# Splitting the expert choice into parts, moving the scatters, and reordering the first loads in a one-core attention and mixture-of-experts kernel

## The chip, the cores and the metric

The kernel runs on one core of a Trainium2 chip. The metric is the time of one execution on the device in microseconds (us), as the median of several runs. A profiled execution gives a span (first to last instruction) and the trace.

## The reference, cut to what matters

The input x holds 16 batches of 128 rows of 128 numbers; ctx_1024 has the same shape. The reference computes two residual blocks:

```python
eh = gelu(ln(ctx @ hist_W + hist_b))                      # per batch: 128 rows x 256
aw = softmax(gelu(eh @ ctx_W1 + b1) @ ctx_W2 + b2)        # one weight per context row
cc = sum(eh * aw)                                         # one vector per batch
kernels = softmax(gelu(ln(cc @ kg_W1 + b)) @ kg_W2 + b)   # 16 heads x 3x3 taps per batch
attn = conv3x3(causal(q k^T), kernels), masked            # q, k, v from layernorm(x)
x = x + tanh(g_xattn) * (softmax(attn) @ v) @ proj_W + proj_b
xt = layernorm(x)
probs = softmax(xt @ gate_w + gate_b)                     # 32 experts, the best 2 are taken
# each expert keeps the first C = 154 rows that chose it, in row order
x = x + tanh(g_ffn) * sum of the 2 chosen experts' gelu(xt @ w1 + b1) @ w2 + b2, weighted
```

So every row must pick two experts, and its place in an expert's list depends on the counts of all rows ahead of it.

## The kernel before, in words

Five engines run hand-written queues, and every dependence is a semaphore: an engine stands still at a wait, and all that is behind the wait in its queue stands with it. The program has these stages.

**Head.** SyncE issues the loads of ctx (four pieces of four batches, L394), then x in two pieces (L396), then 23 constants (L400), masks, zeros and expert weights. ScalarE issues the context weights histw and histb (L750) and seven more. TensorE waits at the start for both histw and histb (semaphore `ld_first`) and for the first ctx piece; it multiplies each batch into one of four PSUM banks (L1313). VectorE adds histb from the bank (L1021), takes row statistics (L1025) and normalises. Later VectorE takes the statistics of x (L1058).

**Causal loop.** `run_causal` has 16 turns b, one for each batch, of four quarter steps hg = 0 to 3, and a drain of 7 turns (b = 16 to 22). The engines run the same steps, shifted. In each quarter step TensorE makes a block of scores in PSUM (L1236, L1237), VectorE takes the row maxima (L956) and their minimum with the band's (L959), ScalarE takes exponentials (L722), TensorE transposes (L1243) and multiplies by the values (L1256). In quarter 2 ScalarE also empties the bank of the output (L741), on which TensorE's L1256 of quarter 3 waits. VectorE also scales queries with the taps (L920, L922). GpSimd multiplies queries and keys for the next turn (L588, L592). Behind attention, a batch goes through projection, residual (L946), row statistics (L493, L498), a power of GpSimd (L470), normalisation (L502), a transpose, and the gate's logits (L510).

**Choice, place, scatter.** The 16 batches form six groups (`GROUPS`): two of four batches, four of two. `choose(dve, g, k)` takes the best (k = 0) or second best (k = 1) expert of a whole group on VectorE, a chain of 5 to 7 instructions, each of which waits for the one before (L527 to L546). Table `CHOICE` names the turn in which a k is done, always in quarter 1, between L498 and the next L956. Running counts are added by GpSimd (L488) for groups 0 to 3 and by VectorE (L551) for groups 4 and 5 (`LONG`). TensorE turns counts into places (L578, L579), VectorE's `place` (L566 to L571) makes row indices, at the turn and quarter in `PLACE`, and GpSimd's indirect DMAs (L481) scatter the rows of batch n, two DMAs a batch, at the turn in `SCATTER`.

**Experts.** When all scatters have landed, SyncE loads tiles of 128 rows (L438), TensorE transposes them (L1304) into bank 6, VectorE copies each out (L1136), and 32 experts run on TensorE (L1417, L1425). A last stage gathers and adds.

## Time and profile before

| what | value |
|---|---|
| median of 3 runs (lowest, highest) | 392.06 us (391.56, 395.09) |
| the profiled execution | 392.22 us |
| its span | 390.4 us |
| TensorE busy | 308.2 us, 79% of the span |
| VectorE busy | 256.2 us, 66% |
| ScalarE busy | 213.3 us, 55% |
| GpSimd busy | 174.4 us, 45% |
| mean granted TensorE clock | 0.892 of full |

The profiled execution lasted 1.8 us more than its span, and lies 0.16 us above the median. A busy share is a mean over stages in which different engines set the pace; each stage must be looked at alone. In the trace the head lies from 0 to about 75 us, the loop's 16 turns from 75.7 to about 255 us, its drain and the last scatters up to 287 us, the experts from 290 to 372 us.

### The profile page before, as it was taken

What the parts mean: (1) busy time and instruction counts of PE and PEld (TensorE: products, weight loads), DVE (VectorE), ACT (ScalarE), POOL (GpSimd) and SP (SyncE); (2) the same over time, 40 slices, a digit from 0 to 9 for tenths busy, and PEclk for the clock granted to TensorE, in tenths of its full rate; (3) what the DMA queues carried; (4) which work ended last, traced back from release to release, by engine and by line L of the source; (5) the groups of instructions that cost most, each with busy time, mean ns of one, the idle gap of its engine ahead of it and who ended that gap; (6) DMA issues with size and microseconds to landing.
All of it is one profiled execution on the core that took longest, in us unless ns stands there. A gap on an engine that the chain in (4) does not pass through costs nothing.

```text
span 390.4 us, 7845 instructions
## 1 busy us (share of the span) xinstructions
PE 308.2 (79%) x2169; PEld 226.1 (58%) x2169; DVE 256.2 (66%) x946; ACT 213.3 (55%) x672; POOL 174.4 (45%) x331
## 2 busy tenths in 40 slices
PE   2749889799999999897988879952119999999900
PEld 1528646565656666465655556531009999999900
DVE  0999755677778888966989767775512444444337
ACT  1048664588878888755876658730014555555500
POOL 4025500534345555523586464776630555544520
PEclk9969896999999999988999889975558999999965
DMA  7897864365543212112221220111124989894137
GB/s 210 202 321 255 277 243 122 112 193 170 168 130 88 62 50 64 32 40 64 63 56 41 67 74 9 34 30 35 36 77 108 314 261 315 272 317 141 42 122 221
DMA packets 61542, 53.09 MB, mean 136 GB/s; under 512 B 8159, under 2 KB 50063, under 8 KB 61327
## 3 DMA queue, kind: packets, MB, share of 16 engines
q1 hardware_dynamic: 56814, 46.70, 39.7%
q0 software_dynamic: 2304, 4.74, 3.6%
q10 hardware_dynamic: 2384, 1.18, 1.1%
q8 instruction: 17, 0.28, 0.3%
q14 instruction: 23, 0.19, 0.2%
HBM read 34.63 MB, written 16.81 MB: 132 GB/s over the span
## 4 chain that ended last, share of the span: by engine, by line
PE 51%; DVE 16%; ACT 9%; POOL 7%; DMA 7%; issue 6%; SPq 2%; DVEq 0%; ACTq 0%; POOLq 0%
PE bank L1425 9%; PE bank L1417 9%; PE bank L1237 8%; PE bank L1304 5%; POOL xs_d L481 4%; DVE room L956 4%; ACT p L722 3%; PE bank L1256 3%; PE bank L1236 2%; PE bank L1243 2%; PE bank L1327 2%; ACT room L704 2%; PE bank L1345 2%; PE bank L1286 2%; DMA histb<-in_histb 2%
## 5 line engine op out<-in xcount | busy, mean ns | idle before, releaser
L722 ACT ACTIVATE p<-bank,room 128x128 f32<-128x128 f32 x256 | 73.1, 371 | 16.0 <-DVE room L959 14.6
L1237 PE MATMUL bank<-eh_all,pre 128*128 128x512 f32 x128 | 67.8, 613 | 0.0
L837 ACT ACTIVATE room<-bank,b 128x154 f32<-128x154 f32 x128 | 39.3, 390 | 43.5 <-PE bank L1417 43.5
L693 POOL DMA_INDIRECT ys_d<-eh_all,dest x40 | 38.3, 957 | 49.4 <-DVE eh_all L1142 48.8
L956 DVE TENSOR_REDUCE room<-bank 128x4 f32<-128x512 f32 x64 | 44.1, 689 | 16.6 <-PE bank L1237 16.1
L716 ACT ACTIVATE pT<-bank 128x512 f32<-128x512 f32 x64 | 38.3, 599 | 29.4 <-PE bank L1243 28.2
L1243 PEld LDWEIGHTS bank<-ident,p 128*128 128x128 f32 x256 | 32.3, 142 | 34.5 <-issue 31.8
L1417 PE MATMUL bank<-room,w1r 128*128 128x154 f32 (+1 forms) x256 | 40.0, 300 | 0.0
L1425 PE MATMUL bank<-room,w2r 128*128 128x154 f32 x256 | 39.0, 295 | 0.1
L1243 PE MATMUL bank<-ident,p 128*128 128x128 f32 x256 | 38.6, 273 | 0.0
L1417 PEld LDWEIGHTS bank<-room,w1r 128*128 128x128 f32 x256 | 35.9, 195 | 0.1
L1256 PE MATMUL bank<-pT,vflat 128*32 128x128 f32 x512 | 27.4, 286 | 10.7 <-ACT room L741 10.1
L1425 PEld LDWEIGHTS bank<-room,w2r 128*128 128x128 f32 x256 | 34.9, 190 | 0.3 <-issue 0.3
L613 POOL TENSOR_TENSOR room<-vflat,room 128x128 f32<-128x128 f32 x16 | 6.5, 406 | 59.7 <-ACT room L726 59.7
L1146 DVE TENSOR_SCALAR eh_all<-bank,b 128x154 f32<-128x154 f32 x32 | 12.1, 378 | 26.1 <-PE bank L1425 26.1
L1237 PEld LDWEIGHTS bank<-eh_all,pre 128*128 128x128 f32 x128 | 25.6, 200 | 2.6 <-issue 0.3
L1236 PE MATMUL bank<-near_b,ident_b 128*128 128x512 bf16 x64 | 25.4, 397 | 1.5 <-ACT p L722 1.1
L592 POOL TENSOR_TENSOR pre<-room,pre 128x128 f32<-128x128 f32 (+1 forms) x64 | 26.0, 436 | 0.0
L1256 PEld LDWEIGHTS bank<-pT,vflat 128*32 128x32 f32 x512 | 10.1, 108 | 22.4 <-ACT room L741 14.3
L588 POOL TENSOR_TENSOR room<-headmask,room 128x320 f32<-128x320 f32 x16 | 12.2, 760 | 23.7 <-ACT pre L789 13.4
L481 POOL DMA_INDIRECT xs_d<-xn,qi x16 | 16.4, 1026 | 13.3 <-DVE qi L571 7.5
L650 POOL COPY eh_all<-room 128x256 f32 x16 | 8.9, 587 | 28.2 <-ACT room L763 28.1
(211 smaller groups left out, 627.7 us busy)
## 6 DMA issues: line engine op xcount, KB each, us to landing
w1r<-in_w SPq DMA_DIRECT2D x32, 256.0 KB, 4.3
w2r<-in_w SPq DMA_DIRECT2D x32, 256.0 KB, 3.8
kd<-pre SPq DMA_DIRECT2D x12, 256.0 KB, 3.5
eh_all<-kd SPq DMA_DIRECT2D x64, 48.0 KB
pre<-qd SPq DMA_DIRECT2D x64, 48.0 KB
xs_d<-in_c_bg SPq DMA_DIRECT2D x1, 2580.0 KB, 11.2
x<-xs_d SPq DMA_DIRECT2D x40, 64.5 KB, 2.6
ys_d<-zeros SPq DMA_DIRECT2D x8, 256.0 KB, 3.1
```

The lines of the kernel that those rows point to most:

```text
L481: pool.indirect_dma_start(xs_d, bass.IndirectOffsetOnAxis(ap=qi[:, k, m:m + 1], axis=0), rows[:, m, :], None).then_inc(s["st_xs"], 16)
L693: pool.indirect_dma_start(ys_d, bass.IndirectOffsetOnAxis(ap=dest[:, g:g + 1], axis=0), yrow[g % RING], None).then_inc(st_ys[g % RING], 16)
L716: act.activation(pT[hg % 2][:].rearrange("p h t -> p (h t)"), bank[4 + hg % 2][:], ACT.Copy).then_inc(s["c_pT"], 1)
L722: ins = act.activation(p[hg % 2][:, hh, :], bank[2 + hg % 2][:, hh * T:(hh + 1) * T], ACT.Exp, bias=nm[u][:, h:h + 1])
L837: ins = act.activation(he[u % 2][:, c, :], bank[2 * (u % 2) + c // 2][:, (c % 2) * CAP:(c % 2 + 1) * CAP], ACT.Gelu, bias=b1[:, e, c:c + 1])
L956: dve.tensor_reduce(nraw[:, hs], bank[2 + hg % 2][:].rearrange("p (h t) -> p h t", h=GHEADS), AX.X, ALU.max, negate=True).then_inc(s["dve_ ...
L1236: pe.matmul(bank[2 + hg % 2][:], ident_b[:], near_b[:].rearrange("p h t -> p (h t)"), start=True, stop=False)
L1237: pe.matmul(bank[2 + hg % 2][:], qs[u][:, hg, :], kbd[u][:, :, hg, :], start=False, stop=True).then_inc(s["c_conv"], 1)
L1243: ins = pe.transpose(bank[4 + hg % 2][:, hh * T:(hh + 1) * T], p[hg % 2][:, hh, :], ident[:])
L1256: ins = pe.matmul(bank[6][32 * hh:32 * hh + 32, g * T:(g + 1) * T], vflat[:, first:first + 32], pT[g % 2][:, hh, :], start=True, stop=True)
L1417: ins = pe.matmul(bank[2 * (u % 2) + c // 2][:, (c % 2) * CAP:(c % 2 + 1) * CAP], w1r[:, u, c * 128:c * 128 + 128], xeT[:, bass.ds(e * STR ...
L1425: ins = pe.matmul(bank[4 + u % 2][:, 0:CAP], w2r[:, u, c, :], he[u % 2][:, c, :], start=c == 0, stop=c == FC - 1)
```

## The change

Four things change.

1. `choose` is cut into six parts (three for each k), and `CHOOSE_AT` puts one part into each quarter step for the first three groups; groups 3 and 4 get three parts in one quarter and three in the next, group 5 all in one. The instruction that lowers the winner's logit (L527) goes to the end of the first k. `place` is cut into three parts for groups 0 and 1. Inside a part each instruction still waits for the one before; between parts other work stands in the queue. The same wait that stood behind an instruction now stands ahead of its successor.
2. The scatters of batches 0 to 7 go one turn later, batches 8, 10 and 11 one, batch 9 two; so batches 6 to 15 come in the drain (turn 16 on), where 8 to 15 did. Running counts of groups 2 and 3 go from GpSimd to VectorE (`LONG` from 12 to 8).
3. TensorE's first multiplication waits for histw and the first batch of ctx, which has a load of its own; VectorE waits for histb. x is loaded behind the 23 constants.
4. The first four expert tiles are transposed into four banks (4 to 7) instead of one after the other through bank 6.

Semaphores st_kern and ld_taps are replaced by two others in a branch that this input does not take.

```diff
-CHOICE = [(8, 9), (12, 13), (14, 15), (16, 16), (18, 18), (20, 20)]
-PLACE = [(10, 2), (14, 2), (16, 2), (17, 2), (18, 3), (20, 3)]
-SCATTER = {10: (0,), 11: (1,), 12: (2,), 13: (3,), 14: (4, 5), 15: (6, 7), 16: (8, 9), 17: (10, 11), 19: (12, 13), 21: (14, 15)}
+CHOOSE_AT = {(8, 1): (0, (0,)), (8, 2): (0, (1,)), (8, 3): (0, (2,)), (9, 0): (0, (3,)), (9, 1): (0, (4,)), (9, 2): (0, (5,)),
+             (12, 1): (1, (0,)), (12, 2): (1, (1,)), (12, 3): (1, (2,)), (13, 0): (1, (3,)), (13, 1): (1, (4,)), (13, 2): (1, (5,)),
+             (14, 3): (2, (0,)), (15, 0): (2, (1,)), (15, 1): (2, (2,)), (15, 2): (2, (3,)), (15, 3): (2, (4,)), (16, 0): (2, (5,)),
+             (16, 3): (3, (0, 1, 2)), (17, 0): (3, (3, 4, 5)), (18, 1): (4, (0, 1, 2)), (18, 2): (4, (3, 4, 5)),
+             (20, 1): (5, (0, 1, 2, 3, 4, 5))}
+PLACE_AT = {(10, 2): (0, (0,)), (10, 3): (0, (1,)), (11, 0): (0, (2,)), (14, 2): (1, (0,)), (14, 3): (1, (1,)), (15, 0): (1, (2,)),
+            (16, 2): (2, (0, 1, 2)), (17, 2): (3, (0, 1, 2)), (18, 3): (4, (0, 1, 2)), (20, 3): (5, (0, 1, 2))}
+COUNTS = {10: 0, 14: 1}
+SCATTER = {11: (0,), 12: (1,), 13: (2,), 14: (3,), 15: (4, 5), 16: (6, 7), 17: (8,), 18: (9, 10, 11), 19: (12, 13), 21: (14, 15)}
-LONG = 12
+LONG = 8
+FIRST_BANKS = [4, 5, 6, 7]
...
-            for u in range(B // QUAD):
+            sp.dma_start(ctxT[:, 0:1, :], a["ctxT"][:, 0:1, :]).then_inc(s["ld_one"], 16)
+            sp.dma_start(ctxT[:, 1:QUAD, :], a["ctxT"][:, 1:QUAD, :]).then_inc(ld_ctx[0], 16)
+            for u in range(1, B // QUAD):
                 sp.dma_start(ctxT[:, u * QUAD:(u + 1) * QUAD, :], a["ctxT"][:, u * QUAD:(u + 1) * QUAD, :]).then_inc(ld_ctx[u], 16)
+            for dst, src in loads:
+                dst = dst[:] if not isinstance(dst, bass.AP) else dst
+                sp.dma_start(dst, src).then_inc(s["ld_const"], 16)
             for u in range(2):
                 sp.dma_start(x[:, u * B // 2:(u + 1) * B // 2, :],
                              a["x"][u * B // 2:(u + 1) * B // 2].rearrange("b t d -> t b d")).then_inc(s["ld_x"], 16)
-            for dst, src in loads:
-                dst = dst[:] if not isinstance(dst, bass.AP) else dst
-                sp.dma_start(dst, src).then_inc(s["ld_const"], 16)
...
-            dve.wait_ge(s["ld_first"], FIRST)
+            dve.wait_ge(s["ld_first"], 16)
...
-            pe.wait_ge(s["ld_first"], FIRST)
+            pe.wait_ge(s["ld_histw"], 16)
+            pe.wait_ge(s["ld_one"], 16)
             for b in range(B):
-                if b % QUAD == 0:
+                if b == 1 or b and b % QUAD == 0:
                     pe.wait_ge(ld_ctx[b // QUAD], 16)
...
+            def first_slots(j):
+                pe.wait_ge(ld_xg[j], 16)
+                transpose(bank[FIRST_BANKS[j]][:, 0:128], xg[:, j, 0:D]).then_inc(s["xeT_ps"], 1)
...
             for j in range(NEED[2]):
-                slots(0, j)
+                first_slots(j)
```

**VectorE, turn 8, quarter 1 and on (group 0, first half of the choice).** Line numbers differ by the added code: L956 before is L989 after, L922 is L955, L502 is L511. `lg` holds the logits, `rank` and `left` the winner's rank, `oh` its one-hot row. Before:

```order
L498 BN_AGGR mv<-st 128x2
L530 TENSOR_REDUCE top<-lg 128x4
L532 TENSOR_TENSOR rank<-lg,top 128x128
L533 TENSOR_TENSOR rank<-rank,down 128x128
L538 TENSOR_REDUCE left<-rank 128x4
L539 TENSOR_TENSOR oh<-down,left 128x128
L956 TENSOR_REDUCE room<-bank 128x4
```

and now:

```order
L507 BN_AGGR mv<-st 128x2
L542 TENSOR_REDUCE top<-lg 128x4
L545 TENSOR_TENSOR rank<-lg,top 128x128
L989 TENSOR_REDUCE room<-bank 128x4
L992 TENSOR_TENSOR room<-room 128x4
L955 SCALAR_TENSOR_TENSOR pre<-room,taps,pre 128x128 x3
L511 TENSOR_SCALAR xn<-x,mv,rs 128x128
L549 TENSOR_TENSOR rank<-rank,down 128x128
L555 TENSOR_REDUCE left<-rank 128x4
L989 TENSOR_REDUCE room<-bank 128x4
```

Five choice instructions stood ahead of one L956; now two stand ahead of each, and the last comes in quarter 3.

**GpSimd, in the drain, turns 17 and 18** (var and rs belong to the power for the row statistics, xr to the second copy of the rows, the DMAs are scatters). Before:

```order
268 L488 TENSOR_TENSOR csum<-csum,cnt 128x32 x2
269 L468 TENSOR_TENSOR var<-mv0,eps 128x1
270 L470 TENSOR_TENSOR rs0<-var,eps 128x1
271 L474 COPY xr<-xn 128x128
272 L481 DMA xs_d<-xn,qi 9216x129
273 L481 DMA xs_d<-xr,qi 9216x129
274 L481 DMA xs_d<-xn,qi 9216x129
275 L481 DMA xs_d<-xr,qi 9216x129
276 L468 TENSOR_TENSOR var<-mv1,eps 128x1
```

and now:

```order
263 L477 TENSOR_TENSOR var<-mv0,eps 128x1
264 L479 TENSOR_TENSOR rs0<-var,eps 128x1
265 L483 COPY xr<-xn 128x128
266 L490 DMA xs_d<-xn,qi 9216x129
267 L490 DMA xs_d<-xr,qi 9216x129
268 L477 TENSOR_TENSOR var<-mv1,eps 128x1
```

The counts have left the queue, and between the power for batch 14 and that for batch 15 stand two scatters instead of four. Those two, and two of batch 9 that stood in turn 16, now come behind the power for batch 15; all in all 20 scatters come in turns 16 to 21, where there were 16.

**SyncE, the first loads.** Before:

```order
L394 DMA x<-in_ctxT 128x512 x4
L396 DMA x<-in_x 128x8x128 x2
L400 DMA gates<-in_g_x 128x1
```

and now:

```order
L400 DMA x<-in_ctxT 128x128
L401 DMA x<-in_ctxT 128x384
L403 DMA x<-in_ctxT 128x512 x3
L406 DMA gates<-in_g_x 128x1
```

The first batch of ctx is a load of its own, and x (now L408) has gone behind the last constant, ahead of the masks.

## Rows read from the trace of the kernel before

**Rows 1.** The page's head.

```profile
span 390.4 us, 7845 instructions
```

**Rows 2.** Stretches: from:to, length, busy us by engine (count), TensorE clock, DMA share, GB/s.

```profile
124.93:155.97 31.04, 30.73 (x242) 19.42 (x241) 27.33 (x91) 25.75 (x87) 15.74 (x39) 1.00 0.20 58
155.97:183.73 27.76, 23.76 (x162) 15.36 (x161) 20.71 (x72) 17.14 (x58) 11.61 (x30) 0.88 0.16 49
183.73:207.02 23.29, 21.70 (x176) 13.71 (x175) 21.39 (x67) 17.81 (x59) 14.50 (x30) 1.00 0.22 62
207.02:234.70 27.68, 22.98 (x150) 14.48 (x149) 21.17 (x73) 16.53 (x57) 15.51 (x34) 0.88 0.19 54
234.70:245.23 10.53, 10.36 (x84) 6.58 (x83) 8.27 (x32) 8.57 (x29) 5.29 (x11) 1.00 0.05 15
```

**Rows 3.** Timeline, turns 8, 9, 11: start, us, engine, line [idle before <- releaser].

```profile
160.08 0.25 DVE L530 TENSOR_REDUCE top<-lg 128x4 f32<-128x128 f32 x1
161.96 0.69 DVE L956 TENSOR_REDUCE room<-bank 128x4 f32<-128x512 f32 x1
165.38 0.43 PE L1256 MATMUL bank<-pT,vflat 128*32 128x128 f32 x8 [1.89 <-ACT room L741]
...
173.87 0.25 DVE L527 SCALAR_TENSOR_TENSOR lg<-oh,lg 128x128 f32<-128x128 bf16 x1
175.99 0.68 DVE L956 TENSOR_REDUCE room<-bank 128x4 f32<-128x512 f32 x1
179.41 0.53 PE L1256 MATMUL bank<-pT,vflat 128*32 128x128 f32 x8 [2.12 <-ACT room L741]
...
200.59 1.10 PE L1224 MATMUL bank<-pre,room 128*96 128x130 f32 x8 [1.44 <-ACT xcT L737]
```

**Rows 4.** Timeline: query scaling alone (turn 7) and beside GpSimd (turn 11).

```profile
146.43 0.67 DVE L920 TENSOR_SCALAR room<-room,taps 128x128 f32<-128x128 f32 x3
...
195.26 0.74 POOL L588 TENSOR_TENSOR room<-headmask,room 128x320 f32<-128x320 f32 x1
195.30 2.41 DVE L920 TENSOR_SCALAR room<-room,taps 128x128 f32<-128x128 f32 x3
```

**Rows 5.** Timeline of the head.

```profile
7.50 8.10 PE L1313 MATMUL bank<-histw,x 128*128 128x256 f32 x24 [7.50 <-DMA histb<-in_histb]
8.88 0.42 DVE L1021 TENSOR_TENSOR pre<-bank,histb 128x256 f32 x1 [7.99 <-PE bank L1313]
11.77 1.40 DVE L1025 BATCH_NORM_STATS2 stats<-pre  x4
21.53 5.03 SPq L409 DMA_DIRECT2D ys_d<-zeros  x8
...
38.85 3.19 DVE L1058 BATCH_NORM_STATS2 stats<-x 128x6 f32<-128x128 f32 x16
```

**Rows 6.** DMA issues: engine, count, KB each, us from issue to landing.

```profile
x<-in_x SPq DMA_DIRECT2D x2, 512.0 KB, 9.7
...
histw<-in_histw ACTq DMA_DIRECT2D x1, 128.0 KB, 3.4
histb<-in_histb ACTq DMA_DIRECT2D x1, 128.0 KB, 6.3
```

**Rows 7.** Timeline of GpSimd in the drain, its first work and last scatter.

```profile
256.11 0.41 POOL L613 TENSOR_TENSOR room<-vflat,room 128x128 f32<-128x128 f32 x1
...
286.04 0.96 POOL L481 DMA_INDIRECT xs_d<-xr,qi  x1 [0.30 <-issue]
```

**Rows 8.** Waits: engine, line <- releaser: us in total, times, longest.

```profile
POOL xs_d L481 <- DVE qi L571: 7.5, 5, 2.2
```

**Rows 9.** Timeline, the experts' first tiles on TensorE.

```profile
290.14 0.48 PE L1304 MATMUL bank<-ident,x 128*128 128x128 f32 x1 [9.60 <-DMA x<-xs_d]
291.10 0.45 PE L1304 MATMUL bank<-ident,x 128*128 128x128 f32 x1 [0.47 <-DVE room L1136]
293.18 2.37 PE L1417 MATMUL bank<-room,w1r 128*128 128x154 f32 x8
```

More of the change, by code:

```diff
@@ L518, in choose, with after @@
             levels = down[:].rearrange("p (o e) -> p o e", o=1).broadcast_to(wide)
-            links = [LINKS[g] + k * (5 if w == 4 else 4)]
+            k = part // 3
+            links = [LINKS[g] + ((0, 2, 4, 6, 8, 10) if w == 4 else (0, 1, 3, 5, 6, 8))[part]]
+            def after():
+                wait(dve, s["c_route"], links[0])
             def link(ins):
@@ L548, in choose @@
+            if n >= LONG and part == 5:
                 dve.wait_ge(s["c_cnt"], g + 1)
```

148 lines of the change are left out of this document (84 added, 64 removed).

## The prediction

> **What bounds the kernel now.** I read the page first: one core, a span of 390.4 us [rows 1], around which the profiled execution has 1.8 us more (392.2 in all, 0.16 above the median). The sum below is made against that execution. Then I cut the causal loop into stretches by turn. Turns 5 to 7 take 31.04 us, 10.35 each, and in them TensorE is busy for all but 0.1 us a turn at the full clock (2.4 GHz), so it sets the pace there; VectorE is busy 9.1 us of a turn and has some 1.2 us to spare [rows 2]. Turns 8 and 9 take 27.76 us, 7.06 over that pace; turns 10 and 11 take 23.29, 2.59 over; turns 12 and 13 take 27.68, 6.98 over; turn 14 takes 10.53, 0.18 over [rows 2]. That is 16.8 us of excess in seven turns, and the four turns that hold half a choice each (8, 9, 12, 13) have 14.0 of it. In them the mean granted clock is 0.88, in the others 1.00.
>
> The timeline shows how that comes about. In turn 8 the choice begins at 160.08, where the next maxima would have begun, and the maxima begin at 161.96: 1.88 us late. The exponentials, the emptying of the bank and at last TensorE's L1256 are late by as much: TensorE stands for 1.89 us. In turn 9 it is 173.87 to 175.99, 2.12 us, and TensorE stands for 2.12 [rows 3]. The two stands are 4.0 of the 7.06; the other 3.05 is the clock, which is down at 1.2 GHz for some us behind each stand: **1.5 us for each fall**. The stand of 1.44 us in turn 11 [rows 3] had no fall behind it (clock 1.00 in rows 2). So a stand between 1.44 and 1.89 may go either way.
>
> Turns 10 and 11 show another thing. Three query scalings that take 0.67 us alone took 2.41 when GpSimd's products began beside them: 1.74 more [rows 4]. The scatter of batch 0, ahead in GpSimd's queue, had put the products there.
>
> **The change part by part.**
>
> *Choice in parts, turns 8 to 15.* The work on VectorE stays: 1.88 + 2.12 = 4.0 us for each group of four [rows 3]. What changes is where it stands. Each part is about 0.6 us. Those in quarters 0, 2 and 3 stand ahead of maxima whose exponentials TensorE wants only a step or more later; those in quarter 1 stand ahead of the maxima of quarter 2, the path that made TensorE stand. The part in turn 8 quarter 1 costs its 0.6. Until quarter 1 of turn 9 three more parts (1.9 us) have piled up, of which VectorE's spare time of one turn, 1.2 us less what it spends waiting for TensorE's own results anyway (I take 0.9), absorbs about half; with its own 0.6 the stand there is about 1.6. Together 2.2 us where 4.0 stood. Below, this can be nothing (if the spare time of two turns, 2.4, and the shift of other work take it all); above, all of 4.0.
>
> The parts now also run where GpSimd's products and sums run. Twelve two-input instructions or so in a group; the row [rows 4] prices three such meetings at 1.74, 0.58 each. If one in seven meets badly, 1.0 us a group; nothing is the lower bound, 12 x 0.58 = 7.0 the upper. I take 1.0, as the choices of before ran beside GpSimd's sums too and showed little of it.
>
> A stand of 1.6 us lies between the two that decide on the clock; I put half a fall, 0.75, on each group. So 2.2 + 1.0 + 0.75 = 3.9 is left of 7.0 in each: **gain 3.1 for turns 8 and 9, and 3.1 for turns 12 and 13**. Turns 10 and 11: the scatter of batch 0 leaves turn 10 and with it the worst meeting, 1.74; the place of group 0, in three parts, adds some 0.4 in turn 11: gain 1.3, bounds 0 and 2.6. Turn 14 gets a part, two thirds of a place and a scatter's effect: loss 0.3; no lower bound but nothing, above 1.0. Turn 15 has no query scaling, so its four parts find room, and what they delay GpSimd is not waiting for: it is scattering batches 4 and 5. **Sum for the loop: 7.2 us**, bounds about 2 and 14.
>
> On that contention the Trainium skill has a rule ("SBUF — State Buffer", section "SBUF: two separate sides"): VectorE and GpSimd share one pair of ports as an exclusive lock; an instruction of VectorE with two SBUF inputs, or in a two-port mode, and one of GpSimd block each other for the whole instruction. The trace agrees as far as it goes: 2.41 against 0.67. By it every part that lies beside GpSimd's products would pay, and the loop would gain little or lose; that is the last rival below.
>
> *Scatters and counts in the drain.* GpSimd works from 256.11 to 287.00 (286.04 + 0.96) [rows 7]: 30.9 us. Of it 16 scatters at 1.26 (0.96 + 0.30) are 20.2; four waits for indices are 7.5 - 2.2 = 5.3 (the 2.2, the longest, lies in turn 14) [rows 8]; 5.4 remain for sums, powers and copies. After: the two count blocks, 0.6 us each, leave the queue, so it begins at 255.5 and has 4.8 of other work; 20 scatters are 25.2; without any wait it would end at 285.5. Waits: between nothing and the old 5.3. GpSimd will stand ahead of the power for batch 14, since VectorE now makes the choice of group 3 (between 2.0 and 4.0 us, as a group of two is less than one of four) between the normalisation of batch 13 and the statistics of batch 14. I take 2.0. End 287.5: **loss 0.5**, bounds a gain of 1.5 and a loss of 3. The clock of TensorE plays no part there; GpSimd is the chain. What is queued behind: nothing but the experts' first loads, which need all scatters.
>
> *Head.* TensorE started at 7.50, released by histb; VectorE's first sum came at 8.88, three steps of TensorE's 0.85 us later the fourth, and statistics at 11.77 [rows 5]. histb landed 6.3 us after its issue at 1.2, histw 3.4 after an earlier one [rows 6], so at about 4.2 at the latest. TensorE can begin there; at 0.85 us a batch four batches are done by about 7.7. VectorE, which still waits for histb at 7.5, then makes four sums of at most 0.42: statistics begin at 7.5 + 1.5 = 9.0 instead of 11.77, 2.8 earlier. Should histb land as soon as histw did, TensorE's fourth batch ends the wait: 8.2, 3.6 earlier. Should the ctx pieces be late, only TensorE's latency of 1.4 (7.50 to 8.88) is saved. Behind it the stretch is VectorE's, at its own pace. **Gain 3.0**, bounds 1.4 and 3.6.
>
> On what x frees: the Trainium skill ("DMA: Bandwidth & Descriptors", section "Issuing engines are not separate DMA queues") says that loads issued by different engines run on the same 16 DMA engines and interleave. By it histb would land sooner once x is out of the way, and the head would gain the 3.6 rather than 2.8.
>
> *x behind the constants.* SyncE reached the zero stores at 21.53 with x and all constants issued [rows 5]; x is now issued by then at the latest, and takes 9.7 us [rows 6]: 31.2. VectorE reads it first at 38.85 [rows 5], after the change at about 35.9. Cost nothing; the cover is 4.7 us, and if it failed each us would count once. Nothing else in SyncE's queue ahead of 21.53 comes later than before.
>
> *Four banks for the first tiles.* TensorE's first transpose is at 290.14, the next waited 0.47 us for VectorE's copy, and the experts' first product came at 293.18 [rows 9]. Without the wait four transposes of about 0.46 end at 292.0: **gain 1.2**. Bounds 0.4 (tiles landing late) and 1.6.
>
> Sum: 3.0 + 7.2 - 0.5 + 1.2 = 10.9 of 392.2: **381.3 us**.
>
> **The rivals.**
>
> *VectorE absorbs the parts.* No stand is long enough for the clock to fall and nothing meets: 0.6 + 0.9 is left in each group, the loop gains 12.5, the head 3.4, the drain breaks even: 392.2 - 12.5 - 3.4 - 1.2 = 375. For it: 2.4 us of spare time in two turns; against: TensorE's 0.1.
>
> *The clock falls all the same.* Stands of 1.6 and more, each with its 1.5 us, and meetings at 2.5 us a group: 2.2 + 2.5 + 1.5 = 6.2 is left of 7.0, the loop gains 2.5: 392.2 - 3.0 - 2.5 + 0.5 - 1.2 = 386. For it: all four stands of 1.9 us and more had a fall behind them.
>
> *The head does not pay.* The change to TensorE's wait does nothing, since histb still holds VectorE, and ctx comes late: 1.4 instead of 3.0, 383. For it: the releaser at 7.50 was histb.
>
> *Nothing in the loop.* The excess only moves to other steps, the loop gains nothing and the drain loses 3: 392.2 - 3.0 + 3.0 - 1.2 = 391, within 1%.
>
> *The lock between VectorE and GpSimd: slower.* Place: the parts and the place thirds that now stand in quarters 2, 3 and 0 of turns 8 to 14, where GpSimd makes products. Price: at 0.58 a meeting, 12 in each group and 6 in the place thirds, 30 x 0.58 = 17 us on an engine with 1.2 to spare, on top of the choice's 8.0, less 6 of spare time, is 19, against 16.8 before; with four falls (6.0) it is 25. The loop then loses 8 and the kernel takes 392.2 + 8 - 3.7 = 396. It decides from about 11 us of meetings with falls, 20 of 30.
>
> **How the numbers follow.** Forecast 0.48, absorbed 0.15, clock 0.20, head 0.05, nothing 0.07, lock 0.05. Range: the forecast with its bounds, the clock and the head cases and the better half of the absorbed one: 376 to 387.5; what is left out is about 2 in 10. One per cent, 3.9 us, is about what a measurement tells from no change. Faster by over 1% (below 388.1): 0.86; within: 0.09; slower by over 1%: 0.05.
>
> **What would show it.** TensorE's first L1313 at about 4.2, VectorE's first statistics at about 9. In turn 9 quarter 3 and turn 13 quarter 3 a stand of about 1.6 us, in turns 8 and 12 of 0.6; granted clock near 1.00 in at least two of these four turns. Turns 8 to 14 in about 82 us instead of 89.3. GpSimd's last scatter 42.3 us after turn 15's first maxima (before, 287.0 - 245.2 = 41.8), with a stand ahead of batch 14's power. Experts' first product 1.9 us after the first transpose, 3.04 before. It is wrong if the loop keeps its 0.88 clock, if the query scaling or the parts stretch beside L588's products, or if the drain is much longer.

## The result, and where the time went

The changed kernel takes 374.62 us (median of 4 runs, 373.59 to 376.98), the kernel before 391.81 beside it: a ratio of 0.9552, with a 95% interval of 0.9484 to 0.9619. Medians are over all runs; ratios and their intervals leave out runs in a slower state, more than 1.5% above the fastest of their kernel. The forecast was 381.3, its range 376.0 to 387.5; the time lies 1.4 us below the range. The gain is 17 us where 10.9 were forecast.

The profiled execution took 374.63 us, with a span of 372.8. Cut at the same events as before, the two traces compare so (us; a stretch begins where the one ahead of it ends):

| stretch, up to | before | after | gain | forecast |
|---|---|---|---|---|
| first maxima of turn 0 | 75.69 | 71.68 | 4.0 | 3.0 |
| first maxima of turn 8 | 80.28 | 80.15 | 0.1 | 0 |
| turns 8 and 9 | 27.76 | 21.93 | 5.8 | 3.1 |
| turns 10 and 11 | 23.29 | 21.25 | 2.0 | 1.3 |
| turns 12 and 13 | 27.68 | 22.88 | 4.8 | 3.1 |
| turn 14 | 10.53 | 10.43 | 0.1 | -0.3 |
| end of the last scatter | 41.77 | 41.76 | 0.0 | -0.5 |
| the experts' first product | 6.18 | 4.96 | 1.2 | 1.2 |
| the experts' last scatter of results | 80.54 | 81.23 | -0.7 | 0 |
| end | 16.68 | 16.53 | 0.15 | 0 |
| sum | 390.4 | 372.8 | 17.6 | 10.9 |

The loop, from turn 8 to turn 14, gained 12.8 instead of 7.2. The stretches of the loop after the change (turns 5 to 7, 8 and 9, 10 and 11, 12 and 13, 14; columns as in [rows 2]):

```profile
120.79:151.83 31.04, 30.42 (x238) 19.41 (x241) 27.34 (x91) 25.75 (x87) 15.75 (x39) 1.00 0.20 59
151.83:173.76 21.93, 20.46 (x161) 12.98 (x162) 19.82 (x72) 17.14 (x58) 11.06 (x30) 1.00 0.20 56
173.76:195.01 21.25, 20.78 (x171) 13.32 (x172) 19.30 (x67) 17.41 (x59) 12.73 (x29) 1.00 0.22 64
195.01:217.89 22.88, 20.34 (x161) 12.78 (x161) 21.25 (x73) 17.06 (x58) 14.82 (x33) 1.00 0.24 67
217.89:228.32 10.43, 10.28 (x85) 6.55 (x86) 6.90 (x27) 8.45 (x29) 5.93 (x13) 1.00 0.06 18
```

The clock column is the first thing to see: 1.00 everywhere, where [rows 2] had 0.88 twice. No fall is left, not half of them. The second is the timeline of turns 8 and 9, VectorE and TensorE (it answers to [rows 3]):

```profile
155.94 0.25 DVE L542 TENSOR_REDUCE top<-lg 128x4 f32<-128x128 f32 x1
156.22 0.29 DVE L545 TENSOR_TENSOR rank<-lg,top 128x128 f32<-128x128 f32 x1
156.43 0.68 DVE L989 TENSOR_REDUCE room<-bank 128x4 f32<-128x512 f32 x1
157.90 1.02 PE L1274 MATMUL bank<-eh_all,pre 128*128 128x512 f32 x2
159.85 0.43 PE L1293 MATMUL bank<-pT,vflat 128*32 128x128 f32 x8 [0.49 <-ACT room L773]
159.92 0.68 DVE L989 TENSOR_REDUCE room<-bank 128x4 f32<-128x512 f32 x1
...
167.10 0.25 DVE L549 TENSOR_TENSOR rank<-rank,down 128x128 f32<-128x128 f32 x1
167.59 0.68 DVE L989 TENSOR_REDUCE room<-bank 128x4 f32<-128x512 f32 x1
171.01 0.42 PE L1293 MATMUL bank<-pT,vflat 128*32 128x128 f32 x8 [0.69 <-ACT room L773]
172.28 0.17 DVE L1004 TENSOR_TENSOR rsum<-bank,room 128x16 f32<-128x16 f32 x1 [1.05 <-PE bank L1321]
```

In turn 8 the part holds the maxima back by 0.49 us (155.94 to 156.43), and TensorE stands 0.49. In turn 9 the part is again 0.49 long and TensorE stands 0.69, not 1.6. By the last row no backlog is left at the end of turn 9: all six parts are done, and VectorE itself waits 1.05 us for TensorE (part of this is TensorE's own stand just before). The slack lies in certain quarters: in turn 8 the maxima of quarter 3 begin 1.0 us after their scores are made (157.90 + 1.02 to 159.92), and TensorE does not stand for it.

The head and the tail (timeline and DMA issues; they answer to [rows 5, 6, 9]):

```profile
3.62 5.50 PE L1349 MATMUL bank<-histw,x 128*128 128x256 f32 x16 [3.62 <-DMA histw<-in_histw]
5.75 0.75 DVE L1056 TENSOR_TENSOR pre<-bank,histb 128x256 f32 x2 [4.85 <-DMA histb<-in_histb]
7.72 1.40 DVE L1060 BATCH_NORM_STATS2 stats<-pre  x4
histb<-in_histb ACTq DMA_DIRECT2D x1, 128.0 KB, 4.2
...
273.26 1.98 PE L1339 MATMUL bank<-ident,x 128*128 128x128 f32 x4 [12.79 <-DMA x<-xs_d]
275.04 2.26 PE L1457 MATMUL bank<-room,w1r 128*128 128x154 f32 x8
277.31 2.26 PE L1457 MATMUL bank<-room,w1r 128*128 128x154 f32 x8
280.77 1.21 PE L1457 MATMUL bank<-room,w1r 128*128 128x154 f32 x8
```

histb landed 4.2 us after its issue, 6.3 before; the statistics begin at 7.72 instead of 11.77. In the tail the first product comes 1.78 us after the first transpose (3.04 before), but the eight-product groups take 2.26 us twice before one takes 1.21.

### The profile page after: what moved, and what is told of

It is laid out like the page before. It is cut to its first block, busy times and chain, and to the rows that moved or that the text cites. A ratio compares the mean times of both kernels' runs of the same rounds, so it can differ in the third digit from the quotient of the medians.

```text
span 372.8 us, 7827 instructions
## 1 busy us (share of the span) xinstructions
PE 298.9 (80%) x2148; PEld 221.1 (59%) x2169; DVE 254.1 (68%) x950; ACT 213.3 (57%) x672; POOL 173.0 (46%) x327
## 4 chain that ended last, share of the span: by engine, by line
PE 46%; DVE 18%; DMA 8%; ACT 8%; POOL 8%; issue 6%; SPq 5%; DVEq 1%; POOLq 0%; ACTq 0%
PE bank L1457 10%; PE bank L1465 9%; PE bank L1274 6%; PE bank L1339 5%; POOL xs_d L490 5%; DVE room L989 4%; DMA kd<-pre 3%; ACT p L754 3%; PE bank L1293 3%; PE bank L1363 2%; ACT room L736 2%; PE bank L1280 2%; ACT room L773 2%; DVE pre L955 2%; DMA pre<-ys_d 2%
## 5 line engine op out<-in xcount | busy, mean ns | idle before, releaser
L1274 PE MATMUL bank<-eh_all,pre 128*128 128x512 f32 x128 | 65.3, 592 | 1.6 <-issue 0.8
L989 DVE TENSOR_REDUCE room<-bank 128x4 f32<-128x512 f32 x64 | 44.0, 688 | 12.4 <-PE bank L1274 12.1
L1457 PE MATMUL bank<-room,w1r 128*128 128x154 f32 (+1 forms) x256 | 40.9, 305 | 0.0
L1457 PEld LDWEIGHTS bank<-room,w1r 128*128 128x128 f32 x256 | 36.7, 199 | 0.0
L1293 PE MATMUL bank<-pT,vflat 128*32 128x128 f32 x512 | 27.3, 285 | 4.5 <-ACT room L773 3.7
L1274 PEld LDWEIGHTS bank<-eh_all,pre 128*128 128x128 f32 x128 | 24.5, 191 | 2.4 <-issue 0.3
L1339 PE MATMUL bank<-ident,x 128*128 128x128 f32 x40 | 11.8, 296 | 12.9 <-DMA x<-xs_d 12.8
L1177 DVE COPY eh_all<-bank 128x128 f32<-128x128 f32 x40 | 11.5, 288 | 14.7 <-PE bank L1339 14.6
L1293 PEld LDWEIGHTS bank<-pT,vflat 128*32 128x32 f32 x512 | 10.1, 108 | 16.2 <-ACT room L773 8.1
```

Of the source, the lines that this page charges most:

```text
L989: dve.tensor_reduce(nraw[:, hs], bank[2 + hg % 2][:].rearrange("p (h t) -> p h t", h=GHEADS), AX.X, ALU.max, negate=True).then_inc(s["dve_ ...
L1274: pe.matmul(bank[2 + hg % 2][:], qs[u][:, hg, :], kbd[u][:, :, hg, :], start=False, stop=True).then_inc(s["c_conv"], 1)
L1293: ins = pe.matmul(bank[6][32 * hh:32 * hh + 32, g * T:(g + 1) * T], vflat[:, first:first + 32], pT[g % 2][:, hh, :], start=True, stop=True)
L1339: return pe.transpose(dst, src, ident[0:src.shape[0], 0:src.shape[0]])
L1457: ins = pe.matmul(bank[2 * (u % 2) + c // 2][:, (c % 2) * CAP:(c % 2 + 1) * CAP], w1r[:, u, c * 128:c * 128 + 128], xeT[:, bass.ds(e * STR ...
```

## The experiments

All are the changed kernel with one thing altered, unless said otherwise. Times are medians; times of turns come from each run's trace. The kernel before, run beside each group of them, had medians of 389.7 to 391.8 us, so times are compared by stretches of the traces, and medians only within a group.

### Is it the cut, and what of it is the clock?

**The choices whole again** (groups 0 and 1 in quarter 1 of turns 8, 9, 12, 13):

```diff
-CHOOSE_AT = {(8, 1): (0, (0,)), (8, 2): (0, (1,)), (8, 3): (0, (2,)), (9, 0): (0, (3,)), ...
+CHOOSE_AT = {(8, 1): (0, (0, 1, 2)), (9, 1): (0, (3, 4, 5)), (12, 1): (1, (0, 1, 2)), (13, 1): (1, (3, 4, 5)), ...
```

> The changed kernel with the choices of groups 0 and 1 put back whole into quarter 1 of turns 8, 9, 12 and 13; places, scatters, head and banks stay as changed. Theory Q (only the block that stands in quarter 1 makes TensorE stand, for its own length, and only stands of about 1.9 us bring the clock down): four stands of 1.9 to 2.3 us and four falls of 1.5 us come back in turns 8, 9, 12 and 13, 5.8 and 4.8 us in the two pairs of turns; time 374.6 + 10.6 = about 385. Rival R (a good part of the loop's gain came from the moved scatters and places, or from the loop's beginning 4 us earlier): less than half comes back, 378 to 380.

Measured: 384.74 us (383.49 to 386.01). Turns 8 to 14 take 87.8 us instead of 76.5, with stands of 1.9 to 2.4 us and a clock of 0.87 to 0.91 in all four turns. The first of the stands, in turn 8:

```profile
161.84 0.43 PE L1289 MATMUL bank<-pT,vflat 128*32 128x128 f32 x8 [2.31 <-ACT room L769]
```

Theory Q holds: in the traces the cut is worth 11.3 us (10.1 by the medians), R falls.

**The same, with TensorE given work in the stands:**

```diff
+                    if b in (8, 9, 12, 13) and hg == 3:
+                        for _ in range(9):
+                            pe.matmul(bank[7][:, 300:428], ident[:], ident[:], start=True, stop=True)
                     if g == 0:
                         wait(pe, s["c_o4sb"], b)
```

> The kernel with the choices of groups 0 and 1 whole in quarter 1 (385 us), with nine products of 128 columns added on TensorE, whose results nobody reads, in each of turns 8, 9, 12 and 13, ahead of the wait for the emptied bank: where TensorE stood for 1.9 to 2.4 us it now works for about 1.8. Theory K (each of the four falls of the clock comes from TensorE's stand and costs 1.5 us behind it): the clock stays at 1.00 in these turns, each still takes the 1.9 us of the block, and turns 8 to 14 take about 82 us instead of 87.8: 385 - 5.8 = 379. Rival L (the excess is the block alone, and the lower clock only fills time in which TensorE would wait anyway): the clock stays up, but the turns keep 13.7 us: 384 to 385.

Measured: 381.46 us (380.91 to 384.05). Turns 8, 9, 12 and 13, first of the whole choice, then with the added products:

```profile
152.00:165.66 13.66, 11.35 (x82) 6.89 (x81) 10.72 (x38) 8.57 (x29) 5.23 (x13) 0.91 0.18 53
165.66:179.56 13.90, 11.99 (x82) 7.32 (x81) 10.16 (x37) 8.54 (x29) 6.29 (x17) 0.87 0.15 40
...
152.49:165.06 12.57, 12.21 (x99) 8.53 (x99) 10.73 (x38) 8.59 (x29) 5.24 (x13) 1.00 0.16 48
165.06:177.33 12.27, 12.04 (x98) 8.53 (x99) 10.27 (x37) 8.59 (x29) 6.30 (x17) 1.00 0.18 50
198.62:210.84 12.22, 11.57 (x94) 8.22 (x92) 11.39 (x37) 8.63 (x29) 7.70 (x16) 1.00 0.22 66
210.84:223.17 12.33, 12.28 (x101) 8.67 (x100) 9.91 (x37) 8.59 (x29) 8.28 (x19) 1.00 0.21 62
```

VectorE's block is as long as ever, the useful products wait as long, and only TensorE's idleness is gone: the clock stays at 1.00 and turns 8 to 14 take 81.5 us instead of 87.8. So of the 11.3 us between the traces, **6.3 are the clock** and 5.0 the stands. K holds, L falls. (The medians differ by 3.3 only. The profiled execution of the whole choice, with four falls, was 1.3 us above its median. Its mean clock was 0.890, that of the other three runs 0.895 to 0.898; a fall of 3.4 us at half the clock is 0.004 of this mean, so by this estimate they had one or two falls fewer.)

**Other sizes in quarter 1** (two parts in turns 8 and 9, one in turn 12, three in turn 13):

```diff
+CHOOSE_AT = {(8, 1): (0, (0, 1)), (8, 2): (0, (2,)), (9, 1): (0, (3, 4)), (9, 2): (0, (5,)),
+             (12, 1): (1, (0,)), (12, 2): (1, (1,)), (13, 1): (1, (2, 3, 4)), (13, 2): (1, (5,)), ...
```

> The changed kernel with blocks of other sizes in quarter 1: two parts (1.1 us) in turns 8 and 9, one part in turn 12, three parts (1.7 us) in turn 13. Theory Q: TensorE stands as long as the block, 1.1, 1.2, 0.7 and 1.7 us instead of 0.5, 0.7, 0.8 and 0.7; the clock stays full behind 1.1; 376.6 if it also stays behind 1.7, 378.1 if it falls there. Rival (the prediction's half a fall for stands between 1.4 and 1.9, and a fall possible at less): falls behind 1.1 too, 381.

Measured: 377.81 us (374.98 to 381.27). TensorE in turns 8, 9 and 13, and the stretches of these turns:

```profile
159.88 0.43 PE L1289 MATMUL bank<-pT,vflat 128*32 128x128 f32 x8 [1.13 <-ACT room L769]
171.26 0.42 PE L1289 MATMUL bank<-pT,vflat 128*32 128x128 f32 x8 [1.13 <-ACT room L769]
215.65 0.43 PE L1289 MATMUL bank<-pT,vflat 128*32 128x128 f32 x8 [2.19 <-ACT room L769]
...
151.22:162.59 11.37, 10.24 (x82) 6.47 (x81) 10.65 (x36) 8.68 (x29) 5.39 (x13) 1.00 0.20 54
162.59:174.15 11.56, 10.43 (x84) 6.63 (x82) 9.64 (x38) 8.57 (x29) 6.11 (x17) 1.00 0.20 59
206.52:220.02 13.50, 11.23 (x74) 7.30 (x71) 10.42 (x39) 8.17 (x29) 8.32 (x19) 0.87 0.19 54
```

Stands of 1.13 us leave the clock alone and cost about themselves; the three parts made a stand of 2.19, longer than the 1.7 expected, and the clock fell. Q holds for 1.1 and misses the size for three parts. The trace shows why: the block took 1.79 us (210.45 to 212.24), and just ahead of it two instructions of VectorE, beside GpSimd's work, took 0.38 and 1.30 us, where they took 0.22 and 1.11 in turn 9 of the changed kernel.

**The kernel before, a second trace** (unchanged):

> The kernel before, unchanged, for a second trace of its head. If histb's late landing of the first trace (7.5 us) is its rule: histb at 7 to 8 us again, VectorE's first statistics at 11.5 to 12, the loop begins at 75 to 76. If it was late by itself once: histb near 5, statistics at 10 or sooner, and the head's gain of 4.0 us between the two first traces was partly luck. The four long stands of turns 8, 9, 12 and 13 stay, 1.9 to 2.3 us each; a turn in which the clock does not fall behind its stand would take 12.2 us instead of 13.8.

Measured: 390.54 us. Turns 8, 9, 12, 13:

```profile
157.12:169.26 12.14, 10.25 (x82) 6.47 (x81) 10.40 (x36) 8.59 (x29) 5.24 (x13) 1.00 0.18 51
169.26:181.63 12.37, 10.24 (x82) 6.46 (x81) 10.33 (x38) 8.60 (x29) 6.38 (x17) 1.00 0.18 50
204.95:216.94 11.99, 9.41 (x70) 5.76 (x69) 11.22 (x36) 7.99 (x28) 7.27 (x15) 1.00 0.22 60
216.94:231.61 14.67, 12.53 (x82) 7.89 (x81) 9.95 (x39) 8.59 (x29) 8.23 (x19) 0.83 0.19 53
```

The stands are those of the first trace (1.9, 2.1, 2.3 and 2.1 us), but behind the first three the clock did not fall. The first three turns are shorter by 1.65, 1.60 and 1.60 us than in the first trace: that is the price of a fall, at the same stand. In turn 13 it fell and stayed low longer (14.67 against 14.09). In the head histb landed at 7.19 us and the statistics began at 11.51, so the late landing of [rows 5] (7.46) was no accident of one trace. So **a stand of this size makes a fall likely, not certain**: of the 17 stands of 1.9 us and more in the five traces that have them, 13 had one; of the stands of 0.4 to 1.5 us in the turns of the loop, none. This holds for the full loop only: in the head, where TensorE is idle more often (busy 2.32 of the 4.33 us up to 44.33 in the changed kernel), the clock fell at 44.33, 0.9 us behind the end of a stand of 1.40. The kernel before had runs from 386.9 to 395.3 us; the number of falls is one cause that the traces show.

### Position or size, and did anything pile up?

**Whole halves in quarter 3:**

```diff
+CHOOSE_AT = {(8, 3): (0, (0, 1, 2)), (9, 3): (0, (3, 4, 5)), (12, 3): (1, (0, 1, 2)), (13, 3): (1, (3, 4, 5)), ...
```

> The changed kernel with the choices of groups 0 and 1 whole, but in quarter 3 of turns 8, 9, 12 and 13 instead of cut over the quarters. Theory Q: quarter 3 is not the path on which TensorE waits soonest, so a block of 1.9 us there makes a stand of 0 to 0.6 us and no fall: 373 to 376. Rival S (the size of the block decides, wherever it stands, as VectorE has only 1.2 us a turn to spare): stands of 1.2 us and more in each of the four turns, with or without falls: 379 to 385.

Measured: 380.33 us (376.86 to 380.89). By the median S wins; the trace says otherwise. Turns 8 to 14 take 79.05 us, 2.6 more than in the changed kernel and 8.8 less than with the same halves in quarter 1, at a clock of 1.00. Of the 8.8, 6.3 are the clock, as the added products showed, and 2.5 the place (79.05 against 81.52). TensorE's single stands were up to 0.8 us, and once 1.30: above the 0.6 of Q and, but for that one, below the 1.2 of S. The other 3.4 us are in the head, which no line of this edit touches: the loop begins at 75.03. The stretches 20 to 25, 25 to 30 and 30 to 36, of the changed kernel and of this one:

```profile
20.00:25.00 5.00, 3.78 (x14) 2.40 (x15) 5.00 (x12) 2.92 (x9) 2.17 (x4) 0.50 0.66 224
25.00:30.00 5.00, 4.92 (x31) 4.08 (x30) 5.00 (x13) 3.39 (x12) 1.46 (x3) 0.77 1.16 400
30.00:36.00 6.00, 5.94 (x50) 5.08 (x48) 5.93 (x22) 5.38 (x18) 3.34 (x6) 1.00 0.97 294
...
25.00:30.00 5.00, 5.00 (x24) 4.66 (x23) 5.00 (x13) 2.81 (x9) 1.39 (x3) 0.50 1.31 454
30.00:36.00 6.00, 6.00 (x31) 5.32 (x30) 5.93 (x22) 3.62 (x11) 1.19 (x3) 0.57 0.94 294
```

The clock falls in TensorE's stand of 6.7 us ahead of 20.9, comes back at 27.3 us in the one and at 35.2 in the other, although TensorE was busy there for 13.9 of the 14.3 us behind its stand. Three of the four runs, the profiled one among them, have a mean clock of 0.893 or 0.894, and the one that took 376.86 has 0.910. The head's low stretches are 10.2 us longer in sum here than in the changed kernel, by estimate 0.014 of the mean clock; so it looks as if three runs had the long head.

**No part in quarter 1:**

```diff
+CHOOSE_AT = {(8, 0): (0, (0,)), (8, 2): (0, (1,)), (8, 3): (0, (2,)), (9, 0): (0, (3,)), (9, 2): (0, (4,)), (9, 3): (0, (5,)),
+             (12, 0): (1, (0,)), (12, 2): (1, (1,)), (12, 3): (1, (2,)), (13, 0): (1, (3,)), (13, 2): (1, (4,)), (13, 3): (1, (5,)), ...
```

> The changed kernel with the six parts of groups 0 and 1 in quarters 0, 2, 3, 0, 2, 3 of two turns, none in quarter 1. Theory Q: the stands of 0.5 to 0.8 us in the last quarter of turns 8, 9, 12 and 13 vanish: 374.6 - 2.4 = 372.2. Rival P (pile-up, as the prediction had it: VectorE's spare time is used up, so the parts push one another until they reach quarter 1's path): the stands stay, perhaps in later turns: 374 to 376.

Measured: 373.57 us (372.82 to 375.78). Turns 8 to 14 take 75.15 us, 1.3 less than in the changed kernel. Between the two theories: half of the 2.4 us came, the other half reappears as stands of 0.2 to 0.5 in other quarters and in turn 10.

**Blocks where there is no choice** (three two-input instructions, 0.6 us, on VectorE; one in turn 2, two in turn 4, three in turn 6):

```diff
+                if (b, hg) in [(2, 2), (4, 2), (4, 3), (6, 0), (6, 2), (6, 3)]:
+                    levels = down[:].rearrange("p (o e) -> p o e", o=1).broadcast_to([128, 4, E])
+                    for to in (rank[:], r1[:, 0, :, :], r1[:, 1, :, :]):
+                        dve.tensor_tensor(to, levels, levels, ALU.mult)
```

> The changed kernel with blocks of three two-input instructions added on VectorE (about 0.6 us each, results that nobody reads) in turns that hold no choice: one block in turn 2 (quarter 2), two in turn 4 (quarters 2, 3), three in turn 6 (quarters 0, 2, 3). This measures VectorE's spare time of a turn, which the prediction took as 1.2 us, and of that 0.9 to be had. Theory P (the prediction): turn 2 stays at 10.35, turns 4 and 5 together cost 0.3 us, turns 6 and 7 together 0.9 us, as what the spare time does not absorb reaches quarter 1 of the next turn. Theory Q (only the path of quarter 1 is tight, and the spare time of a turn is larger than it looks, since some of VectorE's instructions get shorter when they are shifted away from GpSimd's): all turns from 2 to 7 within 0.2 us of 10.35.

Measured: turn 2 takes 10.32 us (10.28 in the run beside it without the block; 10.26 to 10.75 in all traces without one). Turns 4 and 5, and 6 and 7:

```profile
110.70:131.91 21.21, 20.29 (x159) 12.89 (x161) 19.79 (x66) 17.14 (x58) 10.64 (x26) 1.00 0.30 86
131.91:153.09 21.18, 20.27 (x159) 12.89 (x161) 20.05 (x70) 17.14 (x58) 10.62 (x26) 1.00 0.19 57
```

Two blocks cost 0.51 us, three 0.49, against 20.70 for two turns. Neither theory had it: the cost does not grow with the load, as P says, and is not nothing, as Q says. What the two and the three share is a block in quarter 3, behind which TensorE stands for 0.37 and 0.18 us in the next turn. So up to 1.8 us in a turn the place seems to count, and VectorE's spare time has not been used up; a block in quarter 3 alone was not run. The time of the run is 376.86.

### The moved scatters

**Only the choices of groups 0 and 1 cut;** places, counts, scatters and the other groups as before:

```diff
+PLACE_AT = {(10, 2): (0, (0, 1, 2)), (14, 2): (1, (0, 1, 2)), (16, 2): (2, (0, 1, 2)), ...
+COUNTS = {10: 0, 14: 1, 16: 2, 17: 3}
+SCATTER = {10: (0,), 11: (1,), 12: (2,), 13: (3,), 14: (4, 5), 15: (6, 7), 16: (8, 9), ...
+LONG = 12
```

> The changed kernel with places, running counts, scatters and the choices of the last four groups as in the kernel before; only the choices of groups 0 and 1 stay cut, besides head and banks. Theory Q: turns 8, 9, 12 and 13 keep their gain (no fall of the clock), turns 10 and 11 lose 2.0 us, since the scatter of batch 0 puts GpSimd's products beside the query scaling of turn 11 again (a stand of 1.4 us); the drain ends 41.8 us after turn 15's first maxima, as in both kernels: about 376.6. Rival (the moved scatters had no part in the loop's gain): 374.6. Rival (the cut parts meet GpSimd's work in another place now and TensorE stands for over 1.9 us): falls come back, 379 or more.

Measured: 377.65 us (375.61 to 379.85). Turns 8 and 9 take 21.92, turns 12 and 13 22.91, as in the changed kernel; turns 10 and 11 take 23.30, 2.05 more, with the stand of 1.5 us in turn 11. From turn 15 to the end of the last scatter 41.8 us in all three kernels: the four scatters more in the drain cost nothing, as GpSimd's waits for indices (7.5 us in [rows 8]) are gone in the changed kernel. The profiled run had the long head (75.12).

### The head

**x ahead of the constants again:**

```diff
+            for u in range(2):
+                sp.dma_start(x[:, u * B // 2:(u + 1) * B // 2, :], ...
             for dst, src in loads:
```

> The changed kernel with x loaded ahead of the constants again; TensorE's early start, the choice in parts, scatters and banks stay. Theory H1 (histb landed 1.8 us sooner because x no longer ran beside it, and that made the head's gain 4.0 instead of the 3.0 forecast): histb lands at 7.5 again, VectorE's first statistics come at 9.0 to 9.5 instead of 7.7, and the loop begins 1.3 to 1.8 us later: about 376. Rival H2 (TensorE's early start alone gave the 4.0; histb's landing varies with nothing to do with x): statistics at 7.7, 374.6.

**The first four batches of ctx in one load again:**

```diff
-            sp.dma_start(ctxT[:, 0:1, :], a["ctxT"][:, 0:1, :]).then_inc(s["ld_one"], 16)
-            sp.dma_start(ctxT[:, 1:QUAD, :], a["ctxT"][:, 1:QUAD, :]).then_inc(ld_ctx[0], 16)
+            sp.dma_start(ctxT[:, 0:QUAD, :], a["ctxT"][:, 0:QUAD, :]).then_inc(ld_ctx[0], 16)
```

> The changed kernel with the first four batches of ctx in one load again, for which TensorE waits beside histw; x stays behind the constants. Theory H3 (histb's landing at 4.9 to 5.4 instead of 7.5 comes from the small first load ahead of it): histb lands at 7 or later, VectorE's first statistics come at 9.0 or later, and the loop begins 1.3 us later or more: about 376. Rival H4 (it comes from neither of the two orders; the first landing of histb in the trace of the kernel before was late by itself): histb at about 5, statistics at 7.5 to 8.5, 374.6 to 375.4.

Measured: 375.20 and 375.84 us. The landing of histb, with x first and then with ctx whole (KB each, us from issue):

```profile
histb<-in_histb ACTq DMA_DIRECT2D x1, 128.0 KB, 3.7
...
histb<-in_histb ACTq DMA_DIRECT2D x1, 128.0 KB, 5.5
```

With the small first load of ctx, x's place does nothing to histb: 3.7 us lies among the 3.2 to 4.2 of the other traces with that load. H1 falls for the landing. The small first load is what lets histb through, 1.3 us sooner than with ctx whole (4.2 in the changed kernel against 5.5): H3 holds for the landing, and the statistics begin at 8.39, 0.7 later. With ctx whole and x ahead it took 6.3 and 6.0 (the two traces of before), so x may count there; one trace each does not show it. The loop begins at 73.02 and 72.88, 1.3 and 1.2 us later than in the changed kernel, as H1 and H3 had it; but the traces whose head is the changed one begin between 71.2 and 73.0 where the clock comes back early, so neither is shown by that.

**The third part of the change alone,** in the kernel before (x behind the constants and ctx's first load cut, as in the diff of the change, and):

```diff
-            pe.wait_ge(s["ld_first"], FIRST)
+            pe.wait_ge(s["ld_histw"], 16)
+            pe.wait_ge(s["ld_one"], 16)
```

> The kernel before with the third part of the change alone (TensorE waits for histw and one batch of ctx, x behind the constants), choices, places, scatters and the experts' first bank as before. Theory: the head gains 4.0 us, nothing else moves: 391 - 4 = 387. If the head's slow form (clock low until 32 us) comes often: 389. Rival (the early head gives back what it gains, since the loop waits for other loads): 390 to 391.

Measured: 389.97 us (383.25 to 393.20), a ratio of 0.9907 (0.9846 to 0.9967), 3.6 us, where the medians differ by 1.4. Statistics at 7.55, the loop begins at 72.11 (75.69 and 76.75 in the two traces of before). In the trace the head's gain stands by itself and is not given back: from there to the end it takes 314.2 us, before 314.7 and 312.0. The median of all runs is the rival's, and one trace does not say how often the gain holds; three of its four long stands had a fall.

### The clock in the tail, and a better version

**36 added products ahead of the experts:**

```diff
+            for _ in range(36):
+                pe.matmul(bank[3][:, 0:128], ident[:], ident[:], start=True, stop=True)
             for j in range(NEED[2]):
                 first_slots(j)
```

> The changed kernel with 36 products of 128 columns added on TensorE, whose results nobody reads, between its last place and the experts' first tile, where it stands for 12.8 us. Theory C (the four banks gained 1.26 us up to the first expert's product, of which 0.7 was given back because the products behind them ran at 1.2 GHz): with TensorE busy the clock is full when the tiles land, the eight products of 2.0 to 2.3 us take about 1.2, and the experts end 2.5 to 3.5 us sooner: 371 to 372. Rival D (the first experts wait for tiles and weights, not for the clock): the same 374.6, or a little over where the added products end late.

**These, no part in quarter 1, and 20 products in the head** (the loop that stands in the last diff of this section, with 20):

> The kernel with the parts of groups 0 and 1 in quarters 0, 2 and 3 only, with the 36 added products ahead of the experts, and with 20 more in the head, behind the context products, where TensorE stands for 6.7 us and its clock falls. Theory C: the head's stretch from 20 to 35 us runs at the full clock and cannot lose the 3.4 us that one head lost to the low clock; the loop begins at 71 us or up to 1.5 sooner; 373.6 - 3.0 - 0.5 = about 370. Rival D: no gain in either place, 373 to 375.

Measured: 377.26 us (375.07 to 379.51) and 374.47 (371.25 to 376.22). In the first the products ended 3.3 us before the tile came, and the first group took 2.12 us again; in the second they ended with it, and it took 1.24. From the end of the last scatter to the end: 102.7 us in the changed kernel, 102.2 and 101.2 here. Eleven traces with the changed kernel's tail lie between 101.8 and 104.1 (median 102.5), so only the second is outside that spread. By the medians C's times (371 to 372, and 370) did not come: the first edit is 2.6 us above the changed kernel, the second equal to it. C holds in the trace, for the products themselves, where TensorE is busy until the tile comes. In the head the clock was 0.84 instead of 0.50 from 20 to 25 us, the loop began at 71.29: nothing gained where the head is short anyway.

**28 and 31 products, so that each stretch ends just before TensorE's next work:**

```diff
             pe.wait_ge(s["ld_hist"], HIST - FIRST)
+            for _ in range(28):
+                pe.matmul(bank[6][:, 0:128], ident[:], ident[:], start=True, stop=True)
```

> The kernel without parts in quarter 1, with 28 added products in the head and 31 ahead of the experts, so that they end just before the work that TensorE waits for. Theory C: the head runs at the full clock from 20 us on, so that its slow form (3.4 us more) does not occur, and the experts' first products take 1.2 us instead of 2.0 to 2.3; the tail gains 2 us against the changed kernel: 370 to 371, with less spread. Rival: the added products delay the tiles or the head by as much: 373 to 375.

> The changed kernel, unchanged, on the chip of the two beside it: 374.6, from 373.5 to 377; a second trace of its head and tail.

> The kernel without parts in quarter 1 and with added products in the head and ahead of the experts, on the same chip as the changed kernel: 371.7, about 3 us under the changed kernel (1.3 from turns 8 to 14, 1.5 to 2 from the tail, the rest from a head that is never slow). Rival (its lower median came from another chip or another day): within 1 us of the changed kernel.

Measured: 371.66 us (370.73 to 373.99) in the first session; in the second 371.34 (370.63 to 371.87), with the changed kernel at 376.58 (375.66 to 379.09) and the kernel before at 391.38 beside it. The ratios to before are 0.9519 (0.9473 to 0.9564) and 0.9672 (0.9615 to 0.9729). TensorE behind the last scatter, of the changed kernel and of this one:

```profile
273.69 2.02 PE L1339 MATMUL bank<-ident,x 128*128 128x128 f32 x4 [12.89 <-DMA x<-xs_d]
275.50 2.26 PE L1457 MATMUL bank<-room,w1r 128*128 128x154 f32 x8
...
262.53 8.92 PE L1484 MATMUL bank<-ident 128*128 128x128 f32 x62 [3.63 <-issue]
273.42 1.22 PE L1455 MATMUL bank<-room,w1r 128*128 128x154 f32 x8
```

The medians differ by 5.2 us, the two profiled executions by 3.8, of which 1.4 are in turns 8 to 14 and 1.9 from the last scatter to the end. Of the 1.9 about 1 us is the products' (101.3 and 101.6 in the two traces of this version, against the median of 102.5 above); the rest is spread. Runs spread over 3.4 us for the changed kernel and 1.2 for this one. That the long head, which the added products would keep away, makes part of that spread would fit: no trace of the changed kernel shows one, but of its ten runs those of 376.98 and 378.11 us have a mean clock of 0.893 and 0.896, the others 0.906 to 0.910. The slowest, 379.09, has 0.907, so it is not the only cause.

## Why the prediction was wrong, by its own steps

Of the 6.7 us between the gain forecast and the gain measured, 5.6 lie in turns 8 to 14. A second trace repeats these turns (76.56 us after 76.50), while the median of that session, 376.58, lies inside the forecast's range: that the first session's median lies outside is partly chance, the loop's gain is not.

**The stand of 1.6 us in turns 9 and 13.** This is the step that failed. It took VectorE's idle time (1.2 us a turn, 0.9 of it to be had) as all that parts in quarters 2, 3 and 0 could lean on, and let the rest push on quarter 1. Measured: stands of 0.69 and 0.70 there, about the part's own 0.5, and VectorE still waiting 1.05 us at the end of turn 9. A block that is ahead of maxima which TensorE wants later is paid out of that slack, in its own quarter (1.0 us late in quarter 3 of turn 8, with no stand); by the next quarter 1 little of it is left (the stand of 0.69 less the part's own 0.49 is 0.2). The added blocks speak for it: three cost no more than two. It isn't the whole of it, as half of what the parts in quarter 1 cost came back elsewhere when they were moved.

**Half a fall of the clock for each group.** With no stand of that size there was no fall, 1.5 us of the sum. The price, 1.5, was nearly right (1.60 to 1.65), but the rows of one trace, with a fall behind each of four stands, could not show that the same stand also goes without one.

**Meetings with GpSimd, 1.0 us a group.** They took place, at the price forecast or above, but cost TensorE nothing that shows in the first group. Of turn 12, VectorE and GpSimd:

```profile
202.75 0.68 DVE L992 TENSOR_TENSOR room<-room 128x4 f32<-128x4 f32 x1
203.31 0.74 POOL L620 TENSOR_TENSOR room<-headmask,room 128x320 f32<-128x320 f32 x1
203.46 1.54 DVE L997 TENSOR_TENSOR room<-room 128x32 f32<-128x32 f32 x1
204.00 1.63 POOL L624 TENSOR_TENSOR pre<-room,pre 128x128 f32<-128x128 f32 x4
```

L992 takes 0.17 and L997 0.19 where GpSimd is still. In this second group the meetings do seem to count: turns 12 and 13 take 0.95 us more than turns 8 and 9, with a stand of 0.78 in turn 12 (0.49 in turn 8) and one of 0.54 in turn 13 (0.18 at that place in turn 9). Without parts in quarter 1, too, turn 12 takes 0.6 more than turn 8 (11.40 against 10.79). So 1.0 fits one group and nothing the other, and no run took the meetings out. In turn 9, on the other hand, the shift took L511 out of a meeting: 0.34 us, 0.87 in turn 7. Here the Trainium skill's rule ("SBUF — State Buffer", section "SBUF: two separate sides") that such instructions block each other agrees with the rows; what the forecast's last rival made of it, that every part beside GpSimd's products would cost the loop, does not follow.

The two pairs of turns thus kept 1.2 and 2.2 us of excess, where the sum had 3.9 each. The rival in which VectorE absorbs the parts had 1.5 each and 375 us, and comes nearest, though its condition that nothing meets did not hold in turn 12.

**Turns 10 and 11:** 2.0 gained instead of 1.3, within its bounds; 0.55 us over the pace is left in the two turns, parts of the place included. **Turn 14:** a gain of 0.1, not a loss of 0.3. **Drain:** 0.0 instead of -0.5, the stand of 2.0 ahead of batch 14's power did not come (the longest wait of that kind is 0.8).

**Head:** 4.0 instead of 3.0, above the upper bound of 3.6. The step that failed is that VectorE waits for histb until 7.5: it landed at 5.4, mainly since the first load of ctx beside it had shrunk from 256 to 64 KB (6.7 with ctx whole, where the gain was 2.8). By how much the 4.0 exceeds the bound is uncertain: the loop's start in traces with this head varies by 1.7 us. The prediction counted that load only for what TensorE may begin with. What it drew from the Trainium skill ("DMA: Bandwidth & Descriptors", section "Issuing engines are not separate DMA queues"), that loads of different engines share the DMA engines, shows for this load (5.5 against 3.2 to 4.2 us); by x, for which it was cited, histb is not touched where that load is small (3.7). **x behind the constants** cost nothing, as forecast.

**Four banks:** 1.26 up to the first product, as forecast; 0.7 of it was given back behind it. The granted clock is 0.50, the lower level, from the first transpose on, 0.54 from 278 to 280 us and 1.00 from 280: two groups of products took 2.26 us, and the third began 5.73 us after the first. In the trace before, the group behind the first (2.37 us, [rows 9]) already took 1.26, and the third began 5.01 us after the first:

```profile
295.56 1.26 PE L1417 MATMUL bank<-room,w1r 128*128 128x154 f32 x8
```

The sum had no term for a clock that is down when the experts begin.

## What to carry to other kernels

Ask of each place in an engine's queue how long its successor's result can wait, and put blocks where it can wait longest; the engine's mean idle time says little on what a block costs. A stand of the engine that sets the pace costs itself, and behind it perhaps a lower clock: price that as a chance, from more than one trace, and where a stand must stay, work that nobody needs kept the clock up here where it lasted until the next real work. Before the first product, look at every load that is issued beside the one waited for, and at its size.
